# Identity products in front of eight waits of TensorE in a masked attention layer

### What is the reference?

```python
h = relu(layernorm(x))
q, k, v = (heads(h @ W + b) for W, b in ((Wq, bq), (Wk, bk), (Wv, bv)))
scores = einsum('bhqd,bhkd->bhqk', q, k) / sqrt(32)
scores = where(adj[:, None] == 0, -inf, scores)
attn = softmax(scores, axis=-1)
out = einsum('bhqk,bhkd->bhqd', attn, v).transpose(0, 2, 1, 3).reshape(b, s, 512)
return x + out @ Wo + bo
```

### Which lines change?

`warm_up` becomes `keep_warm`, with the bank as an argument, and is called in front of eight more waits: two in the prologue (the last rows of the layer norm, the low part of the first query), the waits for the stacks of units 1 and 2, the waits for the rows of maxima of units 6 and 7, and the waits for seeded scores 8 and 9 of the last unit. Each product is 128 x 128 times 128 x 128 in bfloat16 into a bank that is free at that point. In `maximum` the wait for a free bank moves ahead of the wait for the stacks, and in `score` units 6 and 7 get a wait for the last exponential of the unit before.

```diff
+WARM_LAST_ROWS, WARM_SPLIT = 10, 16
+WARM_STACK = {1: 28, 2: 12}
+WARM_ROWS = {6: 16, 7: 12}
+WARM_SEEDED = {8: 8, 9: 8}
...
+            def keep_warm(to, products):
+
+                for _ in range(products):
+                    pe.matmul(to[:, 0:P], identb[:, :], identb[:, :], start=True, stop=True)
...
                 if u == 0 and n % T == 0:
                     pe.wait_ge(first_stack_in[n // T], 3 * DMA)
+                wait(pe, max_done, u * MAXIMA + (n + 1 - MAX_BANKS))
                 if u > 0 and n == 0:
+                    keep_warm(max_bank_of(phase, g, n), WARM_STACK.get(u, 0))
                     pe.wait_ge(stack_in, u * (STACK_DMAS * DMA))
-                wait(pe, max_done, u * MAXIMA + (n + 1 - MAX_BANKS))
...
                 if j == 0 and s == 0:
 
+                    if u in WARM_ROWS:
+                        pe.wait_ge(exp_done, u * SCORES - 1)
+                        keep_warm(score_bank_of(u, s, j), WARM_ROWS[u])
                     pe.wait_ge(rows_in, (u + 1) * (2 * DMA))
...
                 if by_vector:
+                    keep_warm(last_banks[1], WARM_SEEDED.get(s * HG + j, 0))
                     pe.wait_ge(last_seeded, s * HG + j + 1 - LAST_SEEDED_FROM)
...
-            warm_up(WARM_UP[0])
+            keep_warm(value_bank, WARM_UP[0])
...
                     if nth == 2:
-                        warm_up(WARM_UP[1])
+                        keep_warm(value_bank, WARM_UP[1])
+                    if nth == 3:
+                        keep_warm(value_bank, WARM_LAST_ROWS)
                     pe.wait_ge(ln_step, FIRST_LN["applied"][nth])
...
                     do_work(kind, nth, prologue_bank(n), 0)
+                    if kind == "q" and nth == 0:
+                        keep_warm(value_bank, WARM_SPLIT)
                     pe.wait_ge(split_ready, T)
```

More of the change, by code:

```diff
@@ L1156, in run_item @@
                 do_work(kind, 0 if kind == "m" else group, work_bank(b, g, s, n), part)
-            def warm_up(products):
-                for _ in range(products):
-                    pe.matmul(value_bank[:, 0:P], identb[:, :], identb[:, :], start=True, stop=True)
             pe.wait_ge(consts, 4)
-            warm_up(WARM_UP[0])
+            keep_warm(value_bank, WARM_UP[0])
             pe.wait_ge(bias_in, 3 * DMA)
```

### Where does the old version spend its time?

How to read it: one execution, slowest core, us unless ns; L and a number is a source line. 1 busy time by engine, 2 the same in 40 slices (tenths; PEclk the granted TensorE clock), 3 DMA queues, 4 the chain that set the end, 5 groups by cost and what they waited for, 6 DMA issues and landing times.

```text
span 260.4 us, 3920 instructions; the slowest of 8 cores (252.9 to 260.4 us)
## 1 busy us (share of the span) xinstructions
PE 238.8 (92%) x1227; PEld 144.0 (55%) x1227; DVE 168.0 (65%) x381; ACT 149.1 (57%) x262; POOL 138.6 (53%) x110
## 2 busy tenths in 40 slices
PE   7789996889899989988999999999987999898995
PEld 7678774564356535634556556665634465522563
DVE  2785980367678936779874076807788577677444
ACT  1555026365467646846886778476945475774630
POOL 4347300636944990599276807682698166962100
PEclk9999999599999999999999999999999999997999
DMA  7995898502700465054008200559246101110004
GB/s 153 295 317 155 173 210 192 166 0 65 179 4 0 108 145 158 0 137 110 1 0 193 55 0 0 130 120 240 81 107 142 40 0 43 43 40 0 0 3 161
DMA packets 15132, 25.82 MB, mean 99 GB/s; under 512 B 2428, under 2 KB 2696, under 8 KB 15112
## 3 DMA queue, kind: packets, MB, share of 16 engines
q1 hardware_dynamic: 15024, 25.55, 38.7%
q10 hardware_dynamic: 88, 0.02, 0.0%
HBM read 10.75 MB, written 2.10 MB: 49 GB/s over the span
## 4 chain that ended last, share of the span: by engine, by line
PE 47%; SPq 12%; ACT 11%; DMA 9%; DVE 9%; issue 8%; POOL 2%; ACTq 0%; DVEq 0%; POOLq 0%
PE work L989 14%; SPq L422 9%; PE value L1097 7%; PE score L1072 6%; PE max L1041 6%; DMA prob_sum<-in_L_gnn_Wv_dram 5%; DMA stacks<-top_lo 4%; ACT probs L683 4%; PE score L1071 4%; DVE max L805 3%; PE work L1106 2%; POOL wv_lo L559 2%; PE max L1091 2%; DVE work L837 2%; ACT recip L699 1%
## 5 line engine op out<-in xcount | busy, mean ns | idle before, releaser
L805 DVE CUSTOM_DVE_ANT_0 max<-max,mask_q 128x512 f32<-128x512 f32 x128 | 86.8, 709 | 43.9 <-PE max L1041 43.3
L683 ACT ACTIVATE probs<-score 128x512 f32<-128x512 f32 x123 | 70.4, 597 | 52.0 <-PE score L1072 48.2
L552 POOL TENSOR_TENSOR prob_sum<-prob_sum,probs 128x512 f32<-128x512 f32 x49 | 63.6, 1327 | 9.9 <-ACT probs L683 9.6
L1072 PE MATMUL score<-stacks 98*128 98x512 f32 x123 | 62.3, 523 | 0.6 <-DVE score L870 0.5
L1041 PE MATMUL max<-stacks 96*128 96x512 f32 x128 | 52.9, 427 | 4.5 <-DMA stacks<-attn_hi 2.7
L545 POOL TENSOR_TENSOR prob_sum<-probs 128x512 f32<-128x512 f32 x28 | 35.8, 1299 | 38.2 <-ACT recip L639 27.5
L1041 PEld LDWEIGHTS max<-stacks 96*128 96x128 f32 x128 | 24.5, 193 | 24.3 <-DVE top L805 9.4
L1097 PE MATMUL value<-probs,v_sb 128*32 128x512 f32 x256 | 34.9, 618 | 0.0
L1071 PE MATMUL score<-mask_k,identb 128*128 128x512 bf16 x74 | 29.2, 395 | 4.8 <-DMA stacks<-top_lo 2.9
L1072 PEld LDWEIGHTS score<-stacks 98*128 98x128 f32 x123 | 24.4, 198 | 6.5 <-DVE score L870 2.9
L689 ACT CAST score<-mask_k 128x512 f32<-128x512 bf16 x40 | 23.7, 591 | 1.9
(11 more groups left out here) (147 smaller groups left out, 372.0 us busy)
## 6 DMA issues: line engine op xcount, KB each, us to landing
stacks<-parts SPq DMA_DIRECT2D x84, 128.0 KB, 2.3
x_sb<-in_x_dram SPq DMA_DIRECT2D x12, 256.0 KB, 4.7
stacks<-attn_hi SPq DMA_DIRECT2D x12, 128.0 KB, 7.3
probs<-in_L_gnn_Wq_dram SPq DMA_DIRECT2D x2, 512.0 KB, 8.0
probs<-in_L_gnn_Wk_dram SPq DMA_DIRECT2D x2, 512.0 KB, 10.4
res<-in_adj_dram SPq DMA_DIRECT2D x4, 256.0 KB, 10.9
prob_sum<-in_L_gnn_Wv_dram SPq DMA_DIRECT2D x1, 1024.0 KB, 13.6
res<-in_L_gnn_Wo_dram SPq DMA_DIRECT2D x1, 1024.0 KB, 11.6
```

Of the source, the lines that this page charges most:

```text
L552: pool.tensor_tensor(prob_sum[:, j, :], prob_sum[:, j, :], probs[:, s % 2, j, :], ALU.add).then_inc(add_done, 1)
L683: act.activation(probs[:, s % 2, j, :], score_bank_of(u, s, j)[:, :], ACT.Exp, scale=SCALE).then_inc(exp_done, 1)
L805: dve.tensor_tensor_reduce(scores[:, :], scores[:, :], mask_q[:, t, :], 1.0, NEG_MAX, ALU.add, ALU.max, top[:, j * T + t:j * T + t + 1]).t ...
L1072: pe.matmul(to[:, :], k_stack[0:3 * DH + 2, slot, j, s * P:(s + 1) * P], q_stack[0:3 * DH + 2, slot, j, :], start=False, stop=True, skip_g ...
```

### How fast was the old version?

| | |
|---|---|
| time, median of 3 runs | 261.39 us (261.06 to 263.27) |
| the profiled execution's own time | 262.22 us |
| its span on the slowest core (5) | 260.4 us |
| spans of the 8 cores | 252.9 to 260.4 us |
| TensorE busy (matmul) | 238.8 us, 92% |
| VectorE, ScalarE, GpSimd busy | 168.0, 149.1, 138.6 us |
| TensorE's share of the chain that ended last | 47% |

### What was predicted before the run?

TensorE was taken to set the pace (busy 92% of the span, 47% of the chain of waits), with the time set by the slowest of eight cores. Slowest span 257.6 us plus 1.8 us gave 259.4 us, range 257.0 to 262.0.

### Faster or slower?

New time over old: 0.9852, so faster.

The changed kernel took 257.91 us (median of 4 executions, 256.96 to 258.40) against 262.07 us (4 executions of the kernel before, run beside it, 261.06 to 263.27). The ratio is 0.9852, with a 95% interval of 0.9811 to 0.9893: 1.5% faster.

What follows compares the result with a forecast made beforehand.

Steps and rivals of the forecast that it cites:

- two low stretches on the slowest core, 5: Half-clock dips on core 5 at 46 to 53 and 236 to 242 us, costing 3.4 and 1.7 us.
- the sum: Core 5's forecast end with both dips gone: 260.4 - 3.4 - 1.7 = 255.3 us.
- The price of one product: One added identity product on TensorE takes about 0.055 us, from fourteen products in 0.94 us.
- a few tenths on cores whose waits are shorter than the padding: Padding in front of short waits delays such cores, core 6 included, by a few tenths of a us.
- The feared overshoot: Padding overshoots short waits while one dip remains; a core like 5 ends at about 264.5 us; slower by over 1%: 0.09.
- the floor of the slowest core: Slowest span after taken as 257.6 us: core 6 took 257.8 at clock 0.999, waiting on transfers padding can't help.
- The step from that core's span to the time: Added to the slowest span: 1.8 us, by which the profiled execution exceeded its longest span.

### Why the prediction held, and the step of it that missed

**The main cause.** The identity products fill idle time in front of waits, and TensorE's clock then stays at 2.4 GHz instead of falling to 1.2 GHz for a few microseconds. In the kernel before, five to six of the eight cores of an execution had such a low stretch somewhere (a mean granted clock under 0.996); with the change none of the 32 cores in four executions had one. The mean span of the slowest core was 259.6 and 260.6 us for the kernel before on two chips (23 and 19 executions) and 256.0 with the change, and the time went from 262.07 to 257.91 us. With every product taken out and the moved waits kept, the kernel took 262.10 us against 261.76 for the kernel before (ratio 1.0004, interval 0.996 to 1.0047), so the moved waits alone give nothing that can be measured.

**The mechanism, as forecast.** The prediction read two low stretches on the slowest core, 5, behind idle gaps, priced them at 3.4 and 1.7 us and put that core at 255.3 us without them. It ended at 254.0 us, at a granted clock of 0.999. One core in one execution is also a matter of luck: its first stacks of unit 1 came at least 1.2 us sooner than in the execution before, about as much as it ended below the sum. The price of one product was right too: estimated at 0.055 us from a row of before, it was (1.74 - 0.62) / 20 = 0.056 us after, from a group of 28 products and one of 8. The Trainium skill has the same figure (TensorE: Matmul & The Clock Gate, section "Wait — 56ns, not 53.3ns?": 55 to 56 ns from start to start at 128 columns and full clock); the trace agrees.

**The padding costs little.** The prediction allowed a few tenths on cores whose waits are shorter than the padding. Cores that had kept the full clock took 254.3 and 254.6 us on average before, on the two chips, and with the change, where all cores kept it, the average was 254.8. In the profiled executions the time in which a core's TensorE was not busy (its span less its matmul time) fell from 20.7 to 14.9 us on average over eight cores, by 5.8 us, and the 110 products take about 110 x 0.056 = 6.2 us: nearly all of them went into idle time. The feared overshoot, to 264.5 us, did not come.

**The step that missed: the floor of the slowest core.** The prediction took 257.6 us as the slowest span after, because core 6 had taken 257.8 us at a clock of 0.999 and padding could not help such a core. Why that core was late was read rightly: core 6 had waited 8.3 us in all for the stacks and their rows of maxima, core 7 3.6 us. The slowest span averaged 256.0 us, so this term was 1.6 us too large, and it makes up all of the difference between 259.4 and 257.9 us. One core of one execution had been taken for the typical late core. Over 23 executions of the kernel before on one chip, the cores at full clock averaged 254.3 us and the longest of 70 reached 257.5 (258.1 of 40 on a second chip); the slowest core of eight, 259.6 us on average, had lost clock in all 23. In the changed kernel the longest of 32 was 256.6 us. In its profiled execution no core drew transfers as late as core 6 had: at most 1.4 us of idle time was left at the stacks and rows, beside some 68 x 0.056 = 3.8 us filled by the products there. Whether that is the draw of the executions or an effect of the change stays open. The step from that core's span to the time, 1.8 us, held. The number came within the range, but the forecast held a change of less than 1% for likelier (0.51) than the gain of over 1% (0.40) that came.

**What the prediction did not see: the maximum over eight cores needs every place covered.** It priced the dips of one core and did not ask what a part of the products would give. With the 28 products in front of unit 1's stacks alone the kernel took 263.29 us (ratio 1.0031, 0.9992 to 1.0069): in its profiled execution no core fell in that stretch, but over all executions 64 of 80 cores fell somewhere. With all groups but that one it took 262.28 us (0.998, 0.9939 to 1.0021), as 34 of 80 cores still had a low stretch. Neither gained anything that can be measured, and together they gave 1.5%. In both kernels every one of the ten executions had at least one core with a low stretch, and such a core was the slowest each time. The first also cost something beyond the clock: its cores at full clock took 256.1 us against 254.6 before, for a reason that stays open. The late groups (the rows of units 6 and 7, the two seeded scores) gave half a per cent alone (260.66 us, 0.9914 to 0.9984). Without them, with only the prologue's and the stacks' products, the kernel took 258.39 us, which is not to be told from the whole change; but one of its four executions took 260.82 us, with a fall at the bare seeded scores on its slowest core. Whether the late groups give anything on top stays open.

**The cover is not complete.** In that execution of 260.82 us the slowest core also fell behind unit 1's 28 products, since the stacks came 1.27 us after the last of them. And with unit 1's products alone one core fell behind a wait of 2.01 us at 119 us, at none of the eight places. That the whole change showed no low stretch rests on four executions.

**Position.** With the same 110 products moved behind their waits the kernel took 261.61 us (ratio 1.0011, 0.9973 to 1.005). There they delay the work: cores at full clock took 256.1 us against 254.1 without products, and on one core the first product of unit 1's stacks started 1.5 us after its data had come. The 12 of 80 cores that still fell ended at 259.9 us on average. So holding the clock is not enough; the products must also stand where they cost no time.

### What carries over to other kernels?

When the granted clock dips below 1.00 on some cores behind an idle gap of TensorE, fill that gap with products into a free bank, in front of the wait, in about the number that the usual gap holds, and count the cores with a dip over several executions before and after. On several cores the time is a maximum, so cover all places at which any core dips before judging; one place alone can show no gain at all. A transfer that comes later than the padding lasts can still cost the clock. And do not take the floor from one core in one execution: take it from the cores that kept their clock in many executions, and remember that the slowest of eight lies above their average (256.0 us here, against 254.8).

### What did the runs show of the hardware that was not expected?

- The same gap can cost the clock or not. In the kernel before, core 3 and core 6 waited equally long for the stacks of unit 1 (1.47 and 1.49 us); core 3 ran its next four products of 512 columns in 1.86 us, core 6 the same four in 1.09. Core 3 first, then core 6, in the timeline of before:

```profile
46.22 0.50 PE L1041 MATMUL max<-stacks 96*128 96x512 f32 x1 [1.47 <-DMA stacks<-attn_hi]
...
48.43 1.86 PE L989 MATMUL work<-h_lo,wq_hi 128*128 128x512 f32 x4
```

```profile
45.68 0.50 PE L1041 MATMUL max<-stacks 96*128 96x512 f32 x1 [1.49 <-DMA stacks<-attn_hi]
...
48.04 1.09 PE L989 MATMUL work<-h_lo,wq_hi 128*128 128x512 f32 x4
```

- In the kernel before the clock also fell on core 5 behind two waits of 0.47 and 0.50 us with 0.5 us of work between them, in the last unit. The other seven cores had the same two waits, and of them only core 2 lost its clock there.
- It fell with a delay: on core 3 the first products behind the gap still ran at full speed from 46.22 us on, and only from 48.4 us did the granted clock read 0.52:

```profile
46.00:48.40 2.40, 1.87 (x7) 1.00 0.01 3
48.40:50.40 2.00, 2.00 (x6) 0.52 0.96 340
```
- One low stretch cost a core more than its clock. With only the late groups kept, the clock read 0.76 over 7 us on three cores, which is 0.24 x 7 = 1.7 us of lost work. The Trainium skill prices it so as well (TensorE: Matmul & The Clock Gate, section "Terms": time at the lower clock times one less the ratio). But cores whose mean clock was 0.990 to 0.996 took 256.7 us on average against 254.3 at full clock, 2.4 us more (the kernel before, 80 and 70 cores of 23 executions); a late transfer that opened the gap may account for the rest, which was not measured apart.
- Work placed just behind a wait still protected the clock in most cases, with 12 of 80 cores low against 36 of 64, although the idle gap itself was left as it was at the stacks of unit 1 (1.61 us on a core that kept its clock).
